# A DLRM tower with two cross layers: folded weights made before the first moments

**Trace summary.** How to read it: one execution, slowest core, us unless ns; L and a number is a source line. 1 busy time by engine, 2 the same in 40 slices (tenths; PEclk the granted TensorE clock), 3 DMA queues, 4 the chain that set the end, 5 groups by cost and what they waited for, 6 DMA issues and landing times.

```text
span 267.3 us, 6005 instructions
## 1 busy us (share of the span) xinstructions
PE 249.6 (93%) x2433; PEld 239.1 (89%) x2433; DVE 193.7 (72%) x397; ACT 177.5 (66%) x409; POOL 172.1 (64%) x175
## 2 busy tenths in 40 slices
PE   7329996999899999999999999999999999999996
PEld 7227665999899999999999999999999999999995
DVE  7374898999999399879937894899389927980000
ACT  7018789457977695679567956795678667866513
POOL 4787777789777777777777777777777776000000
PEclk9858999689999999999999999999999999999999
DMA  5985001101375521011111100110011102000000
GB/s 103 279 235 112 14 12 15 17 7 20 58 105 103 93 37 15 15 21 32 15 15 24 29 15 14 27 27 15 14 29 25 15 15 27 15 0 2 16 12 0
DMA packets 18662, 10.98 MB, mean 41 GB/s; under 512 B 6675, under 2 KB 18108, under 8 KB 18508
## 3 DMA queue, kind: packets, MB, share of 16 engines
q1 hardware_dynamic: 10910, 7.12, 10.4%
q0 software_dynamic: 5376, 2.76, 9.5%
q10 hardware_dynamic: 2350, 0.73, 1.1%
HBM read 9.92 MB, written 0.68 MB: 40 GB/s over the span
## 4 chain that ended last, share of the span: by engine, by line
PE 81%; DVE 9%; DMA 5%; ACT 2%; SPq 1%; issue 1%; DVEq 0%
PE ring L580 31%; PE z_bank L598 21%; PE ring L551 6%; PE h_bank L621 6%; DMA early<-in_L_rec_W_dram 5%; PE hot_p L565 4%; DVE cin L306 4%; PE ring L609 3%; PE ring L613 3%; PE ring L611 3%; DVE pairs L439 3%; PE h_bank L628 2%; PE ring L541 1%; DVE early L306 1%; ACT cubic_w L663 1%; SPq L248 1%
## 5 line engine op out<-in xcount | busy, mean ns | idle before, releaser
L298 POOL DMA_INDIRECT rows_e<-in_tbl_dram,ids_all x168 | 171.4, 1020 | 53.3 <-issue 50.9
L580 PEld LDWEIGHTS ring<-block_e,pairs 128*80 128x80 f32 (+1 forms) x1024 | 98.9, 177 | 4.5 <-issue 4.4
L580 PE MATMUL ring<-block_e,pairs 128*80 128x44 f32 (+1 forms) x1024 | 99.9, 265 | 2.9 <-ACT block_e L701 2.9
L439 DVE TENSOR_TENSOR pairs<-emb_p,emb_t 128x512 f32<-128x512 f32 (+1 forms) x48 | 63.1, 1343 | 0.3
L598 PE MATMUL z_bank<-early,cubic_w 128*128 128x128 f32 x496 | 57.2, 276 | 0.9 <-ACT cubic_w L663 0.9
L598 PEld LDWEIGHTS z_bank<-early,cubic_w 128*128 128x128 f32 x496 | 56.0, 192 | 1.1 <-ACT cubic_w L663 1.1
L711 ACT ACTIVATE early<-ring 128x432 f32<-128x432 f32 x64 | 34.0, 531 | 18.4 <-PE ring L580 17.5
L696 ACT ACTIVATE block_e<-emb_t 32x256 f32<-32x256 f32 x64 | 42.1, 657 | 1.4
L430 DVE STREAM_TRANSPOSE emb_t<-rows_e 128x256 f32<-128x256 f32 (+3 forms) x48 | 15.5, 349 | 30.7 <-DMA rows_e<-in_tbl_dram,ids_all 29.9
L717 ACT ACTIVATE early<-ring 64x160 f32<-64x160 f32 x64 | 19.0, 297 | 20.4 <-PE ring L580 20.0
L439 DVE TENSOR_TENSOR pairs<-hot_p,emb_t 128x800 f32<-128x800 f32 (+1 forms) x32 | 27.8, 912 | 0.3
(11 more groups left out here) (84 smaller groups left out, 259.4 us busy)
## 6 DMA issues: line engine op xcount, KB each, us to landing
rows_e<-in_tbl_dram,ids_all POOLq DMA_INDIRECT x168, 2.6
cin<-gram_rows SPq DMA_DIRECT2D x6, 312.5 KB
early<-in_L_rec_W_dram SPq DMA_DIRECT2D x1, 1664.0 KB, 13.2
wt<-in_W_top_dram SPq DMA_DIRECT2D x2, 512.0 KB, 10.5
gram_rows<-early SPq DMA_DIRECT2D x8, 80.0 KB
pairs<-in_tbl_dram SPq DMA_DIRECT2D x5, 125.0 KB
pairs<-gram_rows ACTq DMA_DIRECT2D x2, 312.5 KB
gram<-gram_rows SPq DMA_DIRECT2D x8, 56.0 KB
```

The source lines that it names most:

```text
L298: nc.gpsimd.indirect_dma_start(out=rows_e[:, k % 2, f * K:(f + 1) * K], out_offset=None, in_=tables[f], in_offset=bass.IndirectOffsetOnAxi ...
L439: nc.vector.tensor_tensor(dst, in0, in1, ALU.mult).then_inc(pairs_ready, 1)
L580: mm = nc.tensor.matmul(bank[0:rows, to:to + Q * cols], pairs[:, u, b, r0:r0 + rows], view(block_flat[u], b * Q * QS + f0, [QS, Q], [1, co ...
```

**Old kernel.**

| what | value |
|---|---|
| median of the runs | 270.71 us |
| the profiled execution: its own time | 269.15 us |
| its span | 267.3 us |
| PE busy | 249.6 us (93%) |
| DVE busy | 193.7 us (72%) |
| ACT busy | 177.5 us (66%) |
| POOL busy | 172.1 us (64%) |
| granted PE clock, mean of the span | 0.968 |

**Reference program.**

```python
e = stack([tbl_f[ids[:, f]] for f in range(26)], axis=1)       # (1024, 26, 32)
x1 = einsum('bik,bjk,hij->bhk', e, e, W1) + b1[None, :, None]   # H = 128
x2 = einsum('bik,bjk,hij->bhk', x1, e, W2) + b2[None, :, None]  # H = 128
z = sum(concatenate([x1, x2], axis=1), axis=-1)                 # (1024, 256)
h = concatenate([z, dense_ctx], axis=1)                         # (1024, 272)
h = maximum(h @ W_top1 + b_top1, 0)                             # 512
h = maximum(h @ W_top2 + b_top2, 0)                             # 256
y = h @ W_top3                                                  # (1024, 1)
```

**Change tried.**

- The folding and the transposes of the folded weights move ahead of the products and moments of tile 0.
- `cin` no longer holds a field's own weights (128 of its 352 columns). TensorE accumulates them in PSUM, with `w1_sym` as the stationary side, together with the folded terms; VectorE folds in one pass (35 instructions) in place of two (35 and 31). Two or three fields share a PSUM bank and a copy out of it.
- The ids of tiles 0 and 1 are spread over the partitions by TensorE, not by a trip through DRAM; those of tiles 2 to 7 still take that trip, now ahead of the first moments' own.
- W2 is loaded ahead of the five picked tables; `one_hot(0)` comes ahead of splitting the tables, and `one_hot(1)` behind the products of tile 0.
- The warm-up matmuls are 8, 4 and 12 where they were 8, 14 and 14; the last 12 stand ahead of the wait for W2.

```diff
@@ -174,14 +176,19 @@
...
         F_CIN = F_GW + 1
-        F_M0 = F_CIN + NF
+        W_AU, W_T = X_AU + N_AU - R1, X_AU - R1
+        CIN = [(f, 2, W_AU) for f in range(0, T0, 2)] + [(f, min(3, NF - f), W_T) for f in range(T0, NF, 3)]
+        F_CIN_A, F_CIN_U, F_CW = F_CIN + GA // 2, F_CIN + GA, F_CIN + len(CIN)
+        F_M0 = F_CW + -(-NV // 4)
         HALF = 6
-        F_CW = F_M0 + 2 * HALF
-        F_T1 = F_CW + -(-NV // 4)
...
...
-        WARM_UP = (8, 14, 14)
+        N_FOLD, N_FOLD_T, N_FOLD_CROSS = 35, 16, 17
+        WARM_UP = (8, 4, 12)
+        N_UNUSED = 4
         N_SPLIT, N_RUNS = 5, len(RUNS)
...
@@ -244,10 +252,12 @@
             sp.dma_start(w1_raw, w1.rearrange("h i j -> h (i j)")).then_inc(w1_in, 16)
             sp.dma_start(bias_in[:, 0:1], b1.rearrange("(h a) -> h a", a=1)).then_inc(b_in, 16)
             sp.dma_start(bias_in[:, 1:2], b2.rearrange("(h a) -> h a", a=1)).then_inc(b_in, 16)
+            sp.dma_start(w2_raw, w2.rearrange("h i l -> h (i l)")).then_inc(w2_in, 16)
             for x, f in enumerate(PICKED):
                 sp.dma_start(raw[:, x * CH * K:(x + 1) * CH * K],
                              tables[f].rearrange("(p c) k -> p (c k)", c=CH)).then_inc(raw_in, 16)
-            sp.dma_start(w2_raw, w2.rearrange("h i l -> h (i l)")).then_inc(w2_in, 16)
+            sp.wait_ge(drained, F_IDS + 1)
+            sp.dma_start(ids_rows, ids_t[:]).then_inc(ids_out, 16)
             sp.dma_start(wt1[:, 0:2, :], w_top1[0:2 * P, :].rearrange("(c p) n -> p c n", p=P)).then_inc(mlp_in, 16)
...
@@ -263,17 +273,17 @@
                 sp.wait_ge(y_ready, k + 1)
                 sp.dma_start(out[batch(k), :].rearrange("b a -> a b"), y_sb[:, k % 2, :]).then_inc(y_out[k % 2], 16)
+            sp.wait_ge(ids_out, 16)
+            sp.wait_ge(drained, F_M0)
+            for k in range(2, TILES):
+                spread_ids(sp, k, ids_rest[:, (k - 2) * NX * P:(k - 1) * NX * P])
             for k in range(TILES):
                 sp.wait_ge(drained, half_end(k, 1))
                 sp.dma_start(singles, ms[N_AU:R2].rearrange("p (t b) -> p t b", b=P)).then_inc(gram_out, 16)
                 sp.wait_ge(gram_out, k * 16 + 16)
                 sp.dma_start(gram[0:G0, 0, :], rows[0:G0, :]).then_inc(gram_in, 16)
                 sp.dma_start(gram[N_AU:G1, 1, :], rows[G0:GT * T0, :]).then_inc(gram_in, 16)
-                if k == 0:
-                    sp.wait_ge(drained, F_T1)
-                    for j in range(2, TILES):
-                        spread_ids(sp, j, ids_rest[:, (j - 2) * NX * P:(j - 1) * NX * P])
                 if k:
                     store(k - 1)
             store(TILES - 1)
...
+            def cells_unused():
+                for row, n, f0 in ((R_AA, GA, 0), (R_UU, GA, GA), (R_TT, GT, T0)):
+                    nc.vector.memset(view(cin, f0 * RW + row, [RW, n], [1, n_pairs(n)]), 0.0).then_inc(no_cells, 1)
+                nc.vector.memset(view(cin, R_ONE, [RW, NF]), 0.0).then_inc(no_cells, 1)
+            def fold(row, n, f0, groups, l0, nl, x0, xi, xl):
+                for d in range(n // 2 + 1):
+                    for i, m, wrap in rotations(n, d):
+                        j = i + d - wrap
+                        dst = view(cin, l0 * RW + row + d * n + i, [n_pairs(n), groups], [RW, nl], [1, m])
+                        of_i, of_j = (view(cin, (f0 + outer) * RW + x0 + other * xi,
+                                           [GA * (RW + xi), groups], [xl, nl], [RW + xi, m])
+                                      for outer, other in ((i, j), (j, i)))
+                        if d == 0:
+                            copy(dst, of_i, folded)
+                        else:
+                            add(dst, of_i, of_j, folded)
+            def fold_cross():
+                add(view(cross, 0, [N_AU, GT], [GA, GA], [1, GA]),
+                    view(cin, GA * RW + X_T, [1, GT], [GT, GA], [RW, GA]),
+                    view(cin, X_T + GA * GT, [1, GT], [RW, GA], [GT, GA]), folded)
+            def fold_weights():
+                dve.wait_ge(drained, F_CIN_A)
+                fold(*FOLD_AA_U)
+                dve.wait_ge(drained, F_CIN_U)
+                fold(*FOLD_T)
+                fold_cross()
+                fold(*FOLD_UU_A)
+                dve.wait_ge(drained, F_CW)
+                fold(*FOLD_TT)
             def ones_row(tile):
                 at = tile * 2 * UB * RS + R_ONE
@@ -404,14 +428,16 @@
             def one_hot(k):
-                dve.wait_ge(ids_spread[k], 16)
                 if k == 0:
                     dve.wait_ge(consts, N_CONSTS)
+                    dve.wait_ge(drained, F_DENSE)
+                elif k == 1:
+                    dve.wait_ge(ring_full, F_M0)
+                else:
+                    dve.wait_ge(ids_spread[k], 16)
                 src, j = (ids_first, k) if k < 2 else (ids_rest, k - 2)
-                dst = hot_first[k] if k < 2 else hot_rest
-                if k == 1:
-                    dve.wait_ge(split, N_SPLIT)
...
+            one_hot(0)
+            init()
+            cells_unused()
             split_tables()
-            one_hot(0)
+            fold_weights()
+            make_tile(0)
             one_hot(1)
-            init()
-            make_tile(0)
-            dve.wait_ge(drained, F_M0)
-            fold(0, fold1)
-            dve.wait_ge(fold1, N_FOLD1)
-            fold(1, fold2)
...
+            for n in range(F_SPREAD, F_DENSE):
+                bank = ring_bank(n)
+                pe.wait_ge(drained, F_IDS + 1)
+                for c, i in enumerate(range((n - F_SPREAD) * 4, min((n - F_SPREAD) * 4 + 4, 2 * NX))):
+                    k, x = divmod(i, NX)
+                    mm = nc.tensor.matmul(bank[0:XP, c * P:(c + 1) * P],
+                                          view(ident[0:NX * TILES, :], x * TILES + k, [0, XP]), ids_t[:],
+                                          start=True, stop=True)
+                mm.then_inc(ring_full, 1)
+            pe.wait_ge(dense_in, 16)
+            for c in range(2):
...
             w2v = w2_raw.rearrange("h (i l) -> h i l", l=NF)
...
-                bank = ring_bank(F_CIN + f)
-                nc.tensor.matmul(bank[:, 0:RW], w2_t[:, f * H:(f + 1) * H], w1_sym,
-                                 start=True, stop=True).then_inc(ring_full, 1)
+            for n, (f0, fields, cols) in enumerate(CIN):
+                bank = ring_bank(F_CIN + n)
+                for c in range(fields):
+                    mm = nc.tensor.matmul(bank[:, c * cols:(c + 1) * cols], w2_t[:, (f0 + c) * H:(f0 + c + 1) * H],
+                                          w1_sym[:, R1:R1 + cols], start=True, stop=True)
+                mm.then_inc(ring_full, 1)
             def pick_rows(k):
...
             def cubic_weights():
-                for n in range(F_CW, F_T1):
+                for n in range(F_CW, F_M0):
                     bank = ring_bank(n)
-                    for c, v in enumerate(CW[(n - F_CW) * 4:(n - F_CW) * 4 + 4]):
-                        pe.wait_ge(fold2, N_FOLD_CROSS if v >= NF else N_FOLD_T if v >= T0 else N_FOLD2)
+                    chunks = CW[(n - F_CW) * 4:(n - F_CW) * 4 + 4]
+                    start = True
+                    for v in sorted(chunks, key=lambda v: v >= NF):
+                        cols = slice(chunks.index(v) * H, (chunks.index(v) + 1) * H)
+                        if v < NF:
+                            nc.tensor.matmul(bank[:, cols], w1_sym[:, 0:R1], w2_t[:, v * H:(v + 1) * H],
+                                             start=start, stop=False)
+                            start = False
+                            continue
+                        for odd_t in range(2):
+                            f = T0 + (v - NF) * 2 + odd_t
+                            nc.tensor.matmul(bank[odd_t * N_AU:(odd_t + 1) * N_AU, cols], w1_sym[:, X_AU:X_AU + N_AU],
+                                             w2_t[:, f * H:(f + 1) * H], start=start, stop=False)
+                    for c, v in enumerate(chunks):
+                        pe.wait_ge(folded, N_FOLD_CROSS if v >= NF else N_FOLD_T if v >= T0 else N_FOLD)
                         rows = cin[:, v * RW:v * RW + R1] if v < NF else cross[:, (v - NF) * P:(v - NF + 1) * P]
-                        mm = nc.tensor.transpose(bank[:, c * H:(c + 1) * H], rows, ident[:])
+                        mm = nc.tensor.matmul(bank[:, c * H:(c + 1) * H], rows, ident[:], start=False,
+                                              stop=(c == len(chunks) - 1))
                     mm.then_inc(ring_full, 1)
...
@@ -630,14 +684,12 @@
                 mm.then_inc(y_full, 1)
             pick_rows(0)
-            for _ in range(WARM_UP[2]):
-                nc.tensor.matmul(z1_bank, ident[:], ident[:], start=True, stop=True)
+            pe.wait_ge(no_cells, N_UNUSED)
+            cubic_weights()
             pe.wait_ge(init_ready, N_INIT)
             moments(0, 0)
             moments(0, 1)
             pick_rows(1)
```

(117 more changed lines are left out.)

1 line of the change is left out of this document (removed).

**Predicted.** The gathers were taken as the floor under TensorE's 7 to 8 us lead: 1.8 + 3.5 = 5.3 us allowed, less about 0.3 us of short waits, gives 5.0 us gained and 265.7 us, range 263.4 to 268.6 us.

**Effect.** The kernel now needs 2.5% less time.

The changed kernel takes 264.06 us (263.77 to 264.09 us in the undisturbed runs), the kernel before 270.73 us: a ratio of 0.9747, 95% interval 0.9721 to 0.9773, 6.7 us less. Some executions of this kernel and of three of the experiments were 1.5% or more longer than the fastest of their kernel; they are left out of the comparisons. The execution traced before took 269.15 us, 1.6 us less than its median; the one traced after took 263.77 us. So the two traces (spans of 267.3 and 261.9 us) show 5.4 of the 6.7 us.

The account below looks back on a forecast made before the run.

Parts of the forecast that it names:

- the gain lies in the order: Folding and transposes run while gathers and products are awaited; TensorE reaches tile 0's moments hardly later, tile 1's earlier.
- 2.6 us for an earlier W2: Load of W2 ahead of the five tables: landing estimated 2 to 3 us earlier, at 15.5 us against 18.06.
- 7 to 8 us at tile 1: TensorE at tile 1: moments begin near 69 us in place of 77, a lead that can't all be kept.
- W2 would land at 15.5 us: Start of the weight chain: W2 queues ahead of five tables and lands at 15.5 us in place of 18.06.
- 5.6 us up to the first product: TensorE's weight chain after W2 lands: 5.6 us for the transposes of W2.
- the moments of tile 0 would begin at 47 us: TensorE reaches them near 47 us: 15.5, then 5.6 transposes, 8.9 product, 1.7 picks, 15.4 own weights and folded terms.
- The products for `cin`: Weight chain on TensorE: the product shrinks to 5184 of 9152 columns, from 15.65 us to 8.9 us.
- own weights with folded terms: TensorE ahead of tile 0's moments: 15.4 us, of which own weights add 8.3 us in 36 matmuls of 128 columns.
- tile 1 would begin at 69 us: TensorE: only moments, picks and sums remain after tile 0's start, so tile 1's moments begin near 69 us, not 77.
- the gathers would give back 3.5 us: POOL's gathers: folding in one pass slows them half as much, giving back about 3.5 of some 7 us lost.
- the gathers cap the gain: Tile 7: gathers lie only 1.8 us ahead of TensorE; with 3.5 us given back the floor allows 5.3 us.
- The rival, 272 us through half the clock during the weight chain,: TensorE at half clock for 16 us of own weights and folded terms: tile 1 8 us or more later; slower 0.06.

**Why the prediction was right, and which steps of it missed.**

**The main cause.** The kernel went from 270.7 to 264.1 us because TensorE starts the transposes of W2 at 12.54 us in place of 18.11, and because the whole weight chain now stands ahead of tile 0, so that this earlier start reaches the end. With the load of W2 alone put back behind the tables, the changed kernel took 270.5 us: the gain was gone, and the moments of tile 0 began 5.6 us later. The early load alone in the old kernel gave 1.9 us (268.44 us): W2 was there at 10.1 us, but after eight transposes TensorE stopped until 18.16 us for copies of ScalarE, which waited for the ids' trip through DRAM. So the start needs the early load and the ids spread by TensorE; the second is read from that trace and from the chain, the trip was not put back alone in the changed kernel. The old order with both was not run either. That it would gain little is argued from the same trace: VectorE folds there only behind the products of tile 0, and TensorE already waited 1.85 us for it.

**That the gain lies in the order.** This step failed. The prediction let TensorE reach the moments of tile 0 hardly later and credited the gain to folding and transposes taken out from behind them. It counted 2.6 us for an earlier W2; without them its own 7 to 8 us at tile 1 would still be 4.4 to 5.4, but with W2 late the new order gained nothing. The order does take out 4.96 us there (21.71 to 16.75 us from the moments of tile 0 to the first sums), but it costs 3.99 us ahead of them, where TensorE now also works on own weights and folded terms, and 1.09 us at the gram transfers (a part of the moments, sent to DRAM and back): together nothing. What was left over is the start, 5.57 us. Without the shorter folding the new order even loses: with own weights back in `cin` and two passes the kernel took 274.3 us.

**That W2 would land at 15.5 us.** Mis-sized. It landed 7.1 us after its issue at 2.80 us, at 9.9 us; ahead of it were only W1 and small loads. The transposes began 2.6 us later still, behind twelve warm-up matmuls, and took 3.15 us at the full clock, where the prediction had 5.6 us up to the first product (4.0 us in the trace).

**That the moments of tile 0 would begin at 47 us.** They began at 45.60 us, by two errors that nearly cancel: the chain on TensorE ended at 41.9 us and not at 47, and the 3.7 us for ScalarE's last copies and block layout were left out. The products for `cin` (9.04 us against 8.9) and own weights with folded terms (14.7 us against 15.4) were sized well.

**That tile 1 would begin at 69 us.** It was 71.15. The prediction gave 22 us from the moments of tile 0 to those of tile 1, and it took 25.6. Behind the wait of 3.7 us the granted clock was 0.50 at 48 to 52 us, and the moments took 15.2 us; with 16 matmuls in that wait they took 11.98 us. The prediction had no term for this, though the kernel before showed it too: behind a wait of 2.93 us its moments of tile 0 took 15.20 us. This agrees with the Trainium skill, "TensorE: Matmul & The Clock Gate", section "What's actually happening": the default is the throttled clock, and activity releases it. Another 0.83 us went to waiting for the gram transfers. The first of them was issued 1 us behind the six id spreads (the copies of the ids of tiles 2 to 7 to all partitions, 17.6 us on the same queue), and the next step could follow only 6.2 us later. With the spreads put behind the gram transfers it followed after 2.2 us, and this wait was gone.

**That the gathers would give back 3.5 us.** They gave 4.5: the last gather started at 220.77 us in place of 225.27. The mechanism held: the folding in one pass slowed the gathers about half as much. During the folding the timeline of GpSimd after has one long gather:

```profile
24.17 0.94 POOL L308 DMA_INDIRECT rows_e<-in_tbl_dram,ids_all  x1 [0.31 <-issue]
25.42 3.57 POOL L308 DMA_INDIRECT rows_e<-in_tbl_dram,ids_all  x1 [0.30 <-issue]
29.29 1.32 POOL L308 DMA_INDIRECT rows_e<-in_tbl_dram,ids_all  x1 [0.30 <-issue]
```

where the kernel before had four, of 2.4 to 3.5 us. One pass loses 3.0 us (2.6 and 0.4 over the interval of 1.25), two lost 6.9. The Trainium skill, "SBUF — State Buffer", section "SBUF: two separate sides", says that VectorE and GpSimd share a pair of ports, locked for a whole instruction, and that a VectorE instruction with two inputs in SBUF takes part in this against a GpSimd instruction that reads SBUF. The traces agree: in the kernel before VectorE ran nothing but additions with both inputs in SBUF from 52.00 to 65.9 us, where the long gathers stand, and the gathers read their row numbers from SBUF. Beside the products of pairs, which have one input in PSUM, they took 0.94 us. No run here moves an input to show it alone.

**That the gathers cap the gain.** This step failed, and it is luck that the 5.0 us it gave lie near the 5.4 us of the traces. The prediction took the end of ScalarE's block layout in tile 7, 1.8 us ahead of TensorE, for the gathers' margin. But that layout stands on ScalarE behind an activation that waits for TensorE, and was again done 1.8 us ahead after the change. The pairs of tile 7, which follow the gathered rows on VectorE alone, were ready 2.6 us ahead of TensorE before and 2.5 us after. From tile 1 to tile 7 TensorE took 158.18 us before and after, and never waited for the gathers. What made less of the 7 to 8 us at tile 1 is TensorE's own clock and the gram transfers.

The gathers do stand close behind at tile 1, 0.3 us. With the 16 matmuls and the id spreads moved behind the gram transfers, TensorE came to tile 1 at 68.03 us, waited 3.13 us at tile 2 and lost 3.2 us of clock, for 267 us in all; with three gathers fewer besides, that wait went and the kernel took 260.1 us. But the rows of tile 2 landed 5.55 us after the start of their last gather there, and 2.47 us in the changed kernel, where the spreads ran earlier. So the wait of 3.13 us is about as long as the 3.1 us by which the spreads' time slowed the landing. What the gathers would cap without that delay stays open.

**The rival, 272 us through half the clock during the weight chain,** did not come: TensorE was never idle for 1 us from 10 to 41.9 us, and the granted clock was 1.00. A short form of it did come with W2 late, where the transposes, behind a wait of 3.97 us, took 4.57 us in place of 3.15.

**The time.** 265.7 us was predicted with a gain of 5.0; the traces show 5.4, and the medians 6.7. The other 1.3 us is that the execution traced before was faster than its kernel's median; what made the others longer is not in a trace here and stays open.

**What to carry to other kernels.**

Before crediting a new order, lay TensorE's work out as stretches between the same landmarks and subtract: work moved from behind a landmark to ahead of it is no gain unless it fills idle time, and only an earlier start or less work remains. An early load pays only if every engine in the chain is free when it lands; look for the queue that another trip holds. Before taking the distance between two engines for a margin, check that the one ahead does not itself wait for the one behind. And a wait that you remove can come back larger: the next path was 0.3 us behind, and a single wait of 3 us cost as much again in clock.

**What the runs showed of the hardware that was not expected.**

- A wait of 3.1 to 4.8 us on TensorE was followed by 2 to 3 us more for the same matmuls: 9.29 us in place of 6.10 at tile 2, 8.07 in place of 6.07 at tile 1. With 16 matmuls in the wait and the id spreads behind the gram transfers, one run kept the granted clock at 1.0 and took 263.57 us, where six others had 0.987 and took about 267.
- Sixteen matmuls whose results nobody reads saved 3.2 us of the next 128, and the kernel still became slower (266.2 us in place of 264.1).
- The DMA issue of one spread of ids held ScalarE's queue for 6.39 us, and six of them SyncE's for 17.6 us.
- Rows gathered while or just after the id spreads were on their way landed 5.5 to 6.0 us after the start of their gather, in the kernel before (tile 2) as in the changed one (tile 1); without them 2.3 to 2.5 us at most tiles.
